# Pauses behind 21 of 32 gathers, layer 1 of the first half between the second half's turns, other strips and one weight load

### What is the reference?

```python
e = stack([tbl_f[ids[:, f]] for f in range(26)], axis=1)      # [2048, 26, 128]
sd = einsum('bfd,bd->bf', e, x)                               # x: dense features [2048, 128]
ss = einsum('bfd,bgd->bfg', e, e)
iu, ju = triu_indices(26, k=1)
z = concatenate([x, sd, ss[:, iu, ju], x], axis=1)            # [2048, 607]
h = maximum(z @ W_top1 + b_top1, 0.0)                         # 512 wide
h = maximum(h @ W_top2 + b_top2, 0.0)                         # 256 wide
y = h @ W_top3                                                # [2048, 1]
```

### What was edited?

Five things change together.

- GpSimd pauses only behind gathers 4 to 24 of 0 to 31; the first 4 and the last 7 have none.
- TensorE does all four groups of the first half's Gram products ahead of the second half's turns, and layer 1 of the first half between the second half's turns 2 and 3. VectorE and ScalarE follow that order, and VectorE does both layer-2 outputs of the first half.
- The strips are of 16, 8 or 10 rows of the pair matrix, five copies for each half instead of four; w1 is laid out to match (pairs that stand twice get zero weights once).
- All weights and biases lie in one array, loaded by one DMA that is issued once the first half's last gathered group has landed; before, there were seven loads, issued right behind the tables.
- VectorE adds the two dense blocks of w1 behind the first half's Gram copies instead of ahead of them.

```diff
+PAUSES = (4, 21)
-STRIPS = [(0, 4, 1, 26), (4, 5, 5, 22), (9, 7, 10, 17), (16, 10, 17, 10)]
-BY_ACT = (1, 3)
+CHUNK_STRIPS = [[(0, 16, 9, 8)], [(0, 16, 17, 8)], [(0, 16, 25, 2), (0, 8, 1, 8)], [(16, 10, 17, 10)]]
+BY_ACT = (1, 2)
+def strip_rows(c):
+
+    at = 0
+    for i0, n, j0, m in CHUNK_STRIPS[c]:
+        yield at, i0, n, j0, m
+        at += n * m
...
         @block.sync
-            sp.dma_start(w1_dense[:, :], w1[PAIR_CHUNKS, :, :]).then_inc(w_dense_in, 16)
-            sp.dma_start(w1_again[:, :], w1[PAIR_CHUNKS + 1, :, :]).then_inc(w_dense_in, 16)
-            sp.dma_start(w1_pairs[:, :, :], w1[0:PAIR_CHUNKS, :, :].rearrange("c p n -> p c n")).then_inc(w_in, 16)
-            sp.dma_start(w2_sb[:, :, :], w2.rearrange("(c p) n -> p c n", p=P)).then_inc(w_in, 16)
-            sp.dma_start(w3_sb[:, :], w3).then_inc(w_in, 16)
-            sp.dma_start(b1_sb[:, :], b1).then_inc(w_in, 16)
-            sp.dma_start(b2_sb[:, :], b2).then_inc(w_in, 16)
+            sp.wait_ge(rows_in[0][GROUPS - 1], 16 * GROUP_SIZES[GROUPS - 1])
+            sp.dma_start(w_all[:, :], weights).then_inc(w_in, 16)
...
-                for c, (i0, n, j0, m) in enumerate(STRIPS):
+                for c in range(PAIR_CHUNKS):
                     if s == 1 and c in BY_ACT:
                         continue
-                    sp.dma_start(z[0:n * m, c, b], gram[i0:i0 + n, j0 - 1:j0 - 1 + m, b]).then_inc(z_in[s][c], 16)
+                    for at, i0, n, j0, m in strip_rows(c):
+                        sp.dma_start(z[at:at + n * m, c, b], gram[i0:i0 + n, j0 - 1:j0 - 1 + m, b]).then_inc(z_in[s][c], 16)
...
         @block.gpsimd
-                    pool.memset(pause[:, :], 0.0).then_inc(paused, 1)
-                    pool.wait_ge(paused, GATHERS * s + n + 1)
+                    k = GATHERS * s + n - PAUSES[0]
+                    if 0 <= k < PAUSES[1]:
+                        pool.memset(pause[:, :], 0.0).then_inc(paused, 1)
+                        pool.wait_ge(paused, k + 1)
...
         @block.vector
-            dve.wait_ge(w_dense_in, 32)
+            gram_out(0)
+            dve.wait_ge(w_in, 16)
             dve.tensor_tensor(w1_dense[:, :], w1_dense[:, :], w1_again[:, :], ALU.add).then_inc(w1_summed, 1)
-            gram_out(0)
-            dve.wait_ge(w_in, 16 * W_LOADS)
+            layer_1_out(0)
             gram_out(1)
-            for s in range(SUBS):
-                layer_1_out(s)
-                layer_2_out(s)
+            layer_2_out(0, 0)
+            layer_2_out(0, 1)
+            layer_1_out(1)
+            layer_2_out(1, 1)
...
         @block.scalar
             looked_up_out(7)
-            turned_out(0, 3)
             looked_up_out(8)
             looked_up_out(9)
+            turned_out(0, 3)
             turned_out(0, 4)
-            turned_out(1, 0)
-            gram_out(0, 0)
-            gram_out(0, 1)
-            turned_out(1, 1)
-            gram_out(0, 2)
-            turned_out(1, 2)
-            gram_out(0, 3)
-            turned_out(1, 3)
-            turned_out(1, 4)
+            for g in range(GRAMS):
+                gram_out(0, g)
+            for g in range(GROUPS):
+                turned_out(1, g)
             for g in range(GRAMS):
                 gram_out(1, g)
             strips_out()
-            layer_2_out(0)
-            layer_2_out(1)
+            layer_2_out_last()
...
         @block.tensor
             for part in range(2):
                 for t in (OH - 2, OH - 1):
                     look_up_part(t, part)
-                if part == 0:
-                    turn(0, GROUPS - 2)
-            turn(0, GROUPS - 1)
+            turn(0, 3)
+            turn(0, 4)
+            for g in range(GRAMS):
+                grams(0, g)
             turn(1, 0)
-            grams(0, 0)
-            grams(0, 1)
-            turn(1, 1)
-            grams(0, 2)
-            turn(1, 2)
-            grams(0, 3)
             pe.wait_ge(w1_summed, 1)
             layer_1_dense(0)
+            turn(1, 1)
+            turn(1, 2)
+            layer_1(0)
             turn(1, 3)
-            layer_1_dense(1, range(0, 1))
+            layer_1_dense(1, range(0, 2))
             turn(1, 4)
-            layer_1_dense(1, range(1, L1_BLOCKS))
+            layer_1_dense(1, range(2, L1_BLOCKS))
             for g in range(GRAMS):
                 grams(1, g)
-            pe.wait_ge(w_in, 16 * W_LOADS)
-            layer_1(0)
             pe.wait_ge(turn_out, GROUPS * SUBS)
             layer_2(0)
```

More of the change, by code:

```diff
@@ L58 @@
 PAUSE = 256
+PAUSES = (4, 21)
 ORDER = [0] + [1 + f for f in ONE_HOT] + [1 + f for f in GATHERED]
 PAIRS = FEATURES * COLS // 2
-STRIPS = [(0, 4, 1, 26), (4, 5, 5, 22), (9, 7, 10, 17), (16, 10, 17, 10)]
-PAIR_CHUNKS = len(STRIPS)
-BY_ACT = (1, 3)
-CHUNK_ROWS = [n * m for _, n, _, m in STRIPS]
+CHUNK_STRIPS = [[(0, 16, 9, 8)], [(0, 16, 17, 8)], [(0, 16, 25, 2), (0, 8, 1, 8)], [(16, 10, 17, 10)]]
+PAIR_CHUNKS = len(CHUNK_STRIPS)
+BY_ACT = (1, 2)
+CHUNK_ROWS = [sum(n * m for _, n, _, m in strips) for strips in CHUNK_STRIPS]
 assert max(CHUNK_ROWS) <= P
-assert all(any(i0 <= i < i0 + n and j0 <= j < j0 + m for i0, n, j0, m in STRIPS)
-           for i in range(FEATURES) for j in range(i + 1, FEATURES))
+def strip_rows(c):
[3 more added lines that the diff above has]
+        at += n * m
 H1, H2 = 512, 256
@@ L92, in lay_out_w1 @@
     chunks = []
-    for i0, n, j0, m in STRIPS:
+    placed = set()
+    for c in range(PAIR_CHUNKS):
         chunk = np.zeros((P, w.shape[1]), w.dtype)
[L95 to L98, removed]
+        for at, i0, n, j0, m in strip_rows(c):
+            for i in range(i0, i0 + n):
+                for j in range(j0, j0 + m):
+                    a, b = sorted((ORDER[i], ORDER[j]))
+                    if a != b and (a, b) not in placed:
+                        placed.add((a, b))
+                        chunk[at + (i - i0) * m + j - j0] = w[D + pair_start(a) + b - a - 1]
         chunks.append(chunk)
+    assert len(placed) == PAIRS
     return np.stack(chunks + [w[:D], w[D + PAIRS:]])
@@ L107, in lay_out_table, with lay_out_weights, build @@
     return full.reshape(P, CHUNKS * D)
-def build(nc, x_t, ids, small, tables, w1, b1, w2, b2, w3, out):
+W_PAIRS_AT = 0
+W_DENSE_AT = PAIR_CHUNKS * H1
+W_AGAIN_AT = W_DENSE_AT + H1
+W2_AT = W_AGAIN_AT + H1
+W3_AT = W2_AT + L1_BLOCKS * H2
+B1_AT = W3_AT + L2_BLOCKS
+B2_AT = B1_AT + L1_BLOCKS
+W_COLS = B2_AT + L2_BLOCKS
+def lay_out_weights(w1, b1, w2, b2, w3):
+    by_part = [lay_out_w1(w1).transpose(1, 0, 2).reshape(P, (PAIR_CHUNKS + 2) * H1),
+               w2.reshape(L1_BLOCKS, P, H2).transpose(1, 0, 2).reshape(P, L1_BLOCKS * H2),
+               w3.reshape(L2_BLOCKS, P).T, b1.reshape(L1_BLOCKS, P).T, b2.reshape(L2_BLOCKS, P).T]
+    return np.concatenate(by_part, axis=1)
+def build(nc, x_t, ids, small, tables, weights, out):
     with ExitStack() as ctx:
@@ L139, in build @@
         z = sb("z", [P, PAIR_CHUNKS, B])
[L140 to L146, removed]
+        w_all = sb("w_all", [P, W_COLS])
+        w1_pairs = w_all[:, W_PAIRS_AT:W_DENSE_AT].rearrange("p (c n) -> p c n", c=PAIR_CHUNKS)
+        w1_dense = w_all[:, W_DENSE_AT:W_AGAIN_AT]
+        w1_again = w_all[:, W_AGAIN_AT:W2_AT]
+        w2_sb = w_all[:, W2_AT:W3_AT].rearrange("p (c n) -> p c n", c=L1_BLOCKS)
+        w3_sb = w_all[:, W3_AT:B1_AT]
+        b1_sb = w_all[:, B1_AT:B2_AT]
+        b2_sb = w_all[:, B2_AT:W_COLS]
         h1 = sb("h1", [P, L1_BLOCKS, B])
@@ L167, in build @@
         rows_in = [[sem(f"rows_in{s}_{g}") for g in range(GROUPS)] for s in range(SUBS)]
-        w_dense_in = sem("w_dense_in")
         w_in = sem("w_in")
@@ L196, in build @@
         z_in = [[sem(f"z_in{s}_{c}") for c in range(PAIR_CHUNKS)] for s in range(SUBS)]
+        Z_LOADS = [len(strips) for strips in CHUNK_STRIPS]
         layer_1_done = sem("layer_1_done")
@@ L204, in build @@
         y_out = sem("y_out")
-        W_LOADS = 5
         def gram_block(s, g, r):
@@ L342, in layer_1_out, with layer_2_out @@
                     biased_relu(h1[:, m, s * P:(s + 1) * P], layer_1_bank(s, m), b1_sb[:, m:m + 1]).then_inc(h1_out, 1)
-            def layer_2_out(s):
-                dve.wait_ge(layer_2_done, L2_BLOCKS * s + 2)
-                biased_relu(h2[:, 1, s * P:(s + 1) * P], layer_2_bank(s, 1), b2_sb[:, 1:2]).then_inc(h2_out_dve, 1)
+            def layer_2_out(s, m):
+                dve.wait_ge(layer_2_done, L2_BLOCKS * s + m + 1)
+                biased_relu(h2[:, m, s * P:(s + 1) * P], layer_2_bank(s, m), b2_sb[:, m:m + 1]).then_inc(h2_out_dve, 1)
             one_hots_first()
@@ L407, in gram_out, with layer_2_out_last @@
                     act.activation(*gram_block(s, g, r), ACT.Copy).then_inc(gram_out_act, 1)
[L409 to L412, removed]
+            def layer_2_out_last():
+                act.wait_ge(layer_2_done, L2_BLOCKS + 1)
+                act.activation(h2[:, 0, P:2 * P], layer_2_bank(1, 0), ACT.Relu, bias=b2_sb[:, 0:1]).then_inc(h2_out_act, 1)
```

(27 more changed lines are left out.)

### What did one profiled run look like?

How to read it: one execution, slowest core, us unless ns; L and a number is a source line. 1 busy time by engine, 2 the same in 40 slices (tenths; PEclk the granted TensorE clock), 3 DMA queues, 4 the chain that set the end, 5 groups by cost and what they waited for, 6 DMA issues and landing times.

```text
span 85.1 us, 1265 instructions; the slowest of 8 cores (83.2 to 85.1 us)
## 1 busy us (share of the span) xinstructions
PE 67.6 (79%) x471; PEld 61.5 (72%) x471; DVE 38.7 (45%) x81; ACT 39.7 (47%) x66; POOL 48.4 (57%) x73
## 2 busy tenths in 40 slices
PE   6919999978998697029999460599999999799790
PEld 4707789968997595029989450599899999769760
DVE  1399948999999999200003330003005430510510
ACT  6795439899999972004473460043405430000011
POOL 4578888888888789788787887885000000000000
PEclk9999999999999999955589999555899999999999
DMA  0697898979775897993211211112023001310000
GB/s 12 134 281 207 200 358 166 360 221 221 210 245 65 162 297 252 335 317 90 62 39 31 62 31 39 54 31 62 9 36 66 1 0 23 54 27 0 0 8 0
DMA packets 5599, 10.14 MB, mean 119 GB/s; under 512 B 1397, under 2 KB 2904, under 8 KB 5592
## 3 DMA queue, kind: packets, MB, share of 16 engines
q1 hardware_dynamic: 4343, 7.84, 31.6%
q0 software_dynamic: 1024, 2.10, 11.7%
q10 hardware_dynamic: 225, 0.11, 0.6%
HBM read 9.60 MB, written 0.00 MB: 113 GB/s over the span
## 4 chain that ended last, share of the span: by engine, by line
POOL 49%; PE 30%; issue 9%; DMA 5%; DVE 2%; ACT 2%
POOL rows L286 36%; POOL pause L290 12%; PE ps_gram L552 12%; PE ps_acc L567 9%; DMA rows<-tbl,ids_sb 3%; PE ps_gram L577 3%; PE ps_turn L577 2%; DMA ids_sb<-ids 2%; PE ps_acc L559 2%; DVE h L337 2%; PE ps_turn L535 2%; ACT ET L400 1%; PE ps_gram L584 1%; ACT y L416 0%
## 5 line engine op out<-in xcount | busy, mean ns | idle before, releaser
L286 POOL DMA_INDIRECT rows<-tbl,ids_sb x32 | 35.6, 1111 | 10.0 <-POOL pause L290 8.4
L524 PE MATMUL ps_acc<-one_hot_vector,parts 128*128 128x256 f32 x128 | 19.1, 307 | 1.4 <-DVE parts L327 1.1
L334 DVE COPY small_raw<-ps_gram 26x208 f32<-26x208 f32 x16 | 5.8, 364 | 29.2 <-PE ps_gram L552 29.0
L524 PEld LDWEIGHTS ps_acc<-one_hot_vector,parts 128*128 128x128 f32 x128 | 17.5, 208 | 2.2 <-DVE parts L327 1.5
L552 PE MATMUL ps_gram<-ET 128*122 128x104 f32 x128 | 16.0, 287 | 0.1
L552 PEld LDWEIGHTS ps_gram<-ET 128*122 128x122 f32 x128 | 15.6, 205 | 0.6 <-ACT ET L400 0.3
L322 DVE TENSOR_SCALAR one_hot_vector<-ids_off 128x512 fp32r<-128x512 f16 x32 | 15.7, 559 | 0.0
L400 ACT ACTIVATE ET<-ps_turn 128x512 f32<-128x512 f32 (+2 forms) x10 | 9.0, 916 | 13.4 <-PE ps_turn L535 13.4
L535 PE MATMUL ps_turn<-ident,rows 128*128 128x128 f32 x32 | 6.5, 333 | 10.0 <-DMA rows<-tbl,ids_sb 10.0
L535 PEld LDWEIGHTS ps_turn<-ident,rows 128*128 128x128 f32 x32 | 4.7, 174 | 10.6 <-issue 9.7
L290 POOL MEMSET pause<- 128x256 f32 x32 | 11.9, 372 | 0.0
(11 more groups left out here) (42 smaller groups left out, 43.7 us busy)
## 6 DMA issues: line engine op xcount, KB each, us to landing
small_raw<-small SPq DMA_DIRECT2D x9, 512.0 KB, 5.4
w_pairs<-w SPq DMA_DIRECT2D x1, 1024.0 KB
small_raw<-small SPq DMA_DIRECT2D x2, 256.0 KB, 5.4
rows<-tbl,ids_sb POOLq DMA_INDIRECT x32, 4.4
w_sb<-w SPq DMA_DIRECT2D x1, 512.0 KB
w_dense<-w SPq DMA_DIRECT2D x1, 256.0 KB, 5.6
w_again<-w SPq DMA_DIRECT2D x1, 256.0 KB, 6.9
x_sb<-x_t SPq DMA_DIRECT2D x1, 128.0 KB, 6.2
```

The costliest lines, as they stand in the source:

```text
L286: pool.indirect_dma_start(out=rows[:, s, n, :], out_offset=None, in_=tables[f], in_offset=bass.IndirectOffsetOnAxis(ap=ids_sb[:, s, n:n + ...
L524: last = pe.matmul(ps_acc[:, t % 2, 0:B], parts[:, (t - 1) % PART_SLOTS, part, c * D:(c + 1) * D], one_hot, start=(c + part == 0), stop=(p ...
```

### How fast was the old version?

| | |
|---|---|
| time, median of 3 runs | 87.18 us (86.34 to 87.35) |
| the profiled execution's own time | 86.91 us |
| its span, slowest core (5) of 8 | 85.1 us (the cores: 83.2 to 85.1) |
| PE, PEld busy | 67.6, 61.5 us |
| DVE, ACT, POOL busy | 38.7, 39.7, 48.4 us |
| chain that ended last, by engine | POOL 49%, PE 30%, issue 9%, DMA 5%, DVE 2%, ACT 2% |
| PE's largest wait | 10.0 us, 4 times, for DMA rows<-tbl,ids_sb |

### What was expected?

GpSimd's gathers, each with a pause and a wait, were taken to bound the kernel before 61.8 us, then TensorE's dense chain of 23.3 us. Gains of 2.3 + 2.9 = 5.2 us off 87.18 gave 82.0 us, range 79.8 to 84.9.

### Did it help?

The edit saved 4.5% of the run time.

The changed kernel took 83.14 us (median of 4 runs, 82.69 to 83.37) against 87.25 us for the kernel before in the same comparison: ratio 0.9545, 95% interval 0.9467 to 0.9623. The profiled execution took 83.3 us, its slowest core (7) has a span of 81.5 us; before, 86.91 and 85.1 us.

What follows compares the result with a forecast made beforehand.

Steps and rivals of the forecast that it cites:

- Behind the Gram products: TensorE after the second half's Gram products start: layer 1 of the first half (3.8 us) leaves, strips bound it, 2.9 us gained.
- should spread a little better: Second half's strips: 16-row copies spread a little better than before; counted within the 2.9 us, no size of its own.
- The pauses: GpSimd's gathers: 11 pauses removed, about 0.6 us each, 6.6 us; last gather issued near 52 instead of 58.65.
- Layer 1 between the turns: TensorE, second half's turns: layer 1 of the first half takes 5.5 to 7 us there, against 3.8 at full clock.
- The front as a whole: Up to the second half's Gram products: they start at about 59.5 us instead of 61.79, 2.3 us gained.
- The weight load: The one load of all weights: stands off the path, with no term in the sum.
- The way to the other side: Gathers stay 1.55 us apart, half-clock layer 1 pushes Gram products to 65: 87.7 us; no own chance, slower overall 0.03.

### Why was the prediction right in direction and range, and where it missed?

I forecast 82.0 us (79.8 to 84.9), 5.2 us off: 2.3 in front of the second half's Gram products and 2.9 behind them. It became 83.14 us, from 87.25. The main cause of the gain is that 32 products of layer 1 of the first half (3.8 us) left the chain behind the Gram products for a stretch in which TensorE waits for gathered rows. That could pay only because the new strips bring the first of the second half's pairs to layer 1 within 2.7 us of their issue, and the rest without another stop. With layer 1 alone put back behind the Gram products the kernel took 85.12 us instead of 83.14. With the strips alone put back it took 88.96 us, more than before the change.

- Behind the Gram products: forecast 2.9 us, measured 3.36 us on every core (14.02 to 10.66 us from their start to the last layer 1). The step was right: layer 1 leaves, and what then binds are the strips, for which TensorE waits 0.96 us (I had allowed 0.9). The 0.46 us more come from a wait that I left out: layer 1 of the first half was followed by 0.53 us in which TensorE waited for VectorE to bring out its result, and this went with it. What I underrated is what the strips' shape is worth. I wrote that 16-row strips "should spread a little better". With the old ones, in the new order, TensorE waited 2.6 to 3.1 us in two pieces, and on six cores its clock then fell to the half level, which cost 1.5 us more (24 products in 4.5 to 4.6 us instead of 3.0). New order without new strips took 91.02 us; with them, all else equal, 84.82 us. Of this difference 2.7 us lie in front, where gathered rows landed 3.2 to 5.2 us after their issue instead of 2.5 to 2.6 while the old strips of the first half moved.
- The pauses: forecast 0.6 us each, 6.6 us at the last gather. This is the step that failed. I took the 0.27 us behind a pause for a part of the pause. It stands between two gathers without a pause as well: they come 1.22 us apart, not 0.95. So a pause costs 0.33 us. One of the eleven stood behind the last gather, where it delays none; ten make 3.3 us. The 32 gathers themselves took 0.85 us more (35.76 instead of 34.91 us together, on the mean of the cores), and the last one started 2.4 us earlier on the mean of the cores. I expected the third turn at 50.6 us; it came at 53.33 on the slowest core and 52.4 on the mean, 1.0 us earlier than before. With all 32 pauses the kernel took 84.37 us and its Gram products started 0.8 us later, so the removal gave about 0.8 to 1.2 us.
- Layer 1 between the turns: forecast 5.5 to 7 us at a clock that fell in the wait, measured 4.8 to 6.2 us over the cores. That the clock falls there and costs was right: with the wait filled by products of constants it was busy for 3.7 to 4.2 us, and the Gram products started 1.4 us earlier. The time did not follow (83.19 us in the one execution that was traced), as the last layer 1 then stopped for a late strip.
- The front as a whole: forecast 2.3 us, measured 0.2 us on the slowest core and 0.6 us on the mean (60.81 to 60.22 us). The rows came 1.0 us earlier, but layer 1 with its 5.9 us now stood where one Gram group and the first half's dense products (3.48 and 1.95 us at the half clock) had stood. Those had moved to an earlier stretch: the first half's Gram products start at 38.43 instead of 43.16 us. That lead was not passed on; TensorE spent 4.2 us waiting for the third turn's rows.
- The weight load: I had it off the path, and it was. Issued behind the tables at once or held back until the rows had landed, both times with all 32 pauses, the ratio to the kernel before was 0.9728 and 0.9723. Seven loads made one, and VectorE's addition behind the first half's Gram copies, were part of every variant and have no price of their own.
- The way to the other side, gathers no closer without pauses and 87.7 us, did not come: they came closer by half of what I had counted.

So on the slowest core a forecast too high by 2.1 us in front was made up in part by one too low by 0.5 us behind: 3.6 us of the span instead of 5.2 (the medians differ by 4.1 us). That the two errors had opposite signs was luck.

### What carries over to other kernels?

When work moves off the end of a chain, price the next thing that binds there, here the copies, with the same care as the work itself: the move without the faster copies lost 4.2%, and with them it won 2.7%. Count with a piece of work also the wait that follows it. Cut small copies so that many DMA engines share each (here 16 rows instead of 4 to 10), and read the DMA share while they move. Before counting a removed instruction's neighbours as removed, look for the same gap where that instruction is absent.

### What did the runs show of the hardware?

- Two gathers with nothing between them still come 1.22 us apart, 0.95 us busy and 0.27 us idle.
- Copies of 4 to 10 rows kept 0.23 to 0.39 of the DMA engines busy, the new ones, mostly of 16 rows, 0.72 and 0.58 in the two busiest microseconds. The first chunk was there after about 4.1 and 2.67 us.
- Gathered rows landed 3.2 to 5.2 us after their issue while copies of 4 to 10 rows moved beside them, and after 2.5 to 2.6 us in the kernel before, where the copies came at another time.
- The clock can fall in the very tail, behind waits that are short: with the old strips TensorE waited 2.4 and 0.3 to 0.7 us for copies, and on six of eight cores the following 24 products ran partly or wholly at the half clock (4.5 to 4.6 us instead of 3.02), on two they did not.
- With the wait in front filled, one packet of 16 KB that loads instructions ran for 0.9 to 1.2 us among the last strips, on all eight cores, and these strips took 2.5 to 3.4 us to move instead of 2.1. On four cores ScalarE's strips stood still for 0.82 to 0.87 us until it had ended. Products that are added only to keep the clock up also move these loads.
